# Quantizer steps from row maxima, context scores on TensorE and new instruction orders in a gated cross-attention + ternary FFN kernel

**Profile.** The page is one execution under the profiler, slowest core; times in us unless marked ns, Lnnn a source line. Parts: engine busy times, 40 slices in busy tenths (PEclk is TensorE's granted clock), DMA queues, the critical chain, the costliest instruction groups (busy, mean ns, idle before and its releaser), DMA issues.

```text
span 175.3 us, 2435 instructions
## 1 busy us (share of the span) xinstructions
PE 136.8 (78%) x699; PEld 68.2 (39%) x699; DVE 143.3 (82%) x271; ACT 104.6 (60%) x168; POOL 120.9 (69%) x183
## 2 busy tenths in 40 slices
PE   0221657750978959859899998799999999999992
PEld 0111543340334525314344444344444444444450
DVE  0149969998999999997997988999999997788631
ACT  3087798795218598676476659664548346645330
POOL 3061537999956789999889898548978886566300
PEclk9999999998599999978999999999999999999999
DMA  4999999900044449018844520471587479345733
GB/s 147 363 382 366 396 401 380 368 17 0 0 82 84 82 86 160 5 35 251 215 94 54 86 56 8 113 201 27 132 218 145 114 180 95 75 105 119 202 120 120
DMA packets 44149, 26.66 MB, mean 152 GB/s; under 512 B 34663, under 2 KB 36712, under 8 KB 44136
## 3 DMA queue, kind: packets, MB, share of 16 engines
q1 hardware_dynamic: 44128, 26.52, 56.5%
q10 hardware_dynamic: 8, 0.00, 0.0%
HBM read 13.89 MB, written 4.19 MB: 103 GB/s over the span
## 4 chain that ended last, share of the span: by engine, by line
PE 34%; POOL 25%; DVE 15%; SPq 9%; DMA 9%; issue 6%; DVEq 0%; POOLq 0%
PE ps L1193 18%; PE ps L1225 16%; DMA c_all<-in_ctx_dram 7%; POOL c_all L415 5%; POOL c_all L394 4%; SPq L256 4%; SPq L252 3%; DVE raw L918 3%; DVE h_max L923 3%; POOL xq L431 2%; POOL ln_r L408 2%; POOL raw L445 2%; POOL h_r L455 2%; DVE bn L822 2%; DMA c_all<-in_x_dram 2%
## 5 line engine op out<-in xcount | busy, mean ns | idle before, releaser
L1193 PE MATMUL ps<-w1T,xqT 128*128 128x512 f16 (+1 forms) x192 | 43.8, 381 | 6.7 <-DMA xqT<-xq 2.7
L1193 PE MATMUL ps<-w2T,xqT 128*128 128x512 f16 (+1 forms) x192 | 43.0, 376 | 6.0 <-ACT w2T L606 4.0
L1225 PE MATMUL ps<-w3T,hqT 128*128 128x512 f16 x176 | 39.8, 379 | 0.4 <-DMA hqT<-hq 0.4
L637 ACT ACTIVATE raw_room<-ps,deq 128x1408 f32<-128x1408 f32 x16 | 22.9, 1429 | 18.2 <-PE ps L1193 18.2
L646 ACT ACTIVATE junk<-raw 128x1408 f16<-128x1408 f32 x16 | 21.9, 1371 | 15.0 <-DVE raw L918 15.0
L1193 PEld LDWEIGHTS ps<-w1T,xqT 128*128 128x128 f16 x192 | 19.1, 102 | 29.4 <-issue 8.5
L1193 PEld LDWEIGHTS ps<-w2T,xqT 128*128 128x128 f16 x192 | 18.9, 101 | 27.8 <-ACT w2T L606 4.1
L918 DVE SCALAR_TENSOR_TENSOR raw<-ps,deq,raw_room 128x1408 f32<-128x1408 f32 x16 | 26.9, 1679 | 2.4 <-PE ps L1193 2.3
L463 POOL TENSOR_SCALAR hq<-raw,h_scale 128x1408 f16<-128x1408 f32 x15 | 23.4, 1563 | 6.0 <-DVE h_scale L931 5.7
L923 DVE TENSOR_REDUCE h_max<-raw 128x1 f32<-128x1408 f32 x16 | 25.7, 1606 | 0.1
L1225 PEld LDWEIGHTS ps<-w3T,hqT 128*128 128x128 f16 x176 | 17.1, 98 | 20.2 <-issue 0.8
(11 more groups left out here) (84 smaller groups left out, 184.3 us busy)
## 6 DMA issues: line engine op xcount, KB each, us to landing
c_all<-in_x_dram SPq DMA_DIRECT2D x16, 256.0 KB, 9.5
out_dram<-out_ring SPq DMA_DIRECT2D x16, 256.0 KB, 2.1
raw<-in_L_ffn_w_dram SPq DMA_DIRECT2D x4, 704.0 KB, 11.0
raw_room<-in_L_ffn_w_dram SPq DMA_DIRECT2D x3, 768.0 KB, 7.3
raw<-in_L_ffn_w_dram SPq DMA_DIRECT2D x3, 768.0 KB, 10.2
c_all<-in_ctx_dram SPq DMA_DIRECT2D x4, 256.0 KB, 9.9
raw_room<-in_L_ffn_w_dram SPq DMA_DIRECT2D x1, 512.0 KB, 5.5
raw<-in_L_ffn_w_dram SPq DMA_DIRECT2D x1, 512.0 KB, 10.3
```

Of the source, the lines that this page charges most:

```text
L637: s.activation(gate[:, t % GATES, :], ps_gate[:, 0:H], ACT.Silu, scale=deq[:, 0, t:t + 1]).then_inc(silu_done, 1)
L1193: last = m.matmul(bank[:, lo:hi], xqT[:, i % XT, k, :], wT[w][:, k, lo:hi], start=(k == 0), stop=(k == KD - 1))
L1225: last = m.matmul(ps_y[t % 2], hqT[:, t % HT, k, :], w3T[:, :, k, :], start=(k == 0), stop=(k == KH - 1))
```

**Starting point.**

- time, median of 3 (lowest to highest): 177.53 us (177.07 to 177.93)
- profiled execution: its time / its span: 177.09 / 175.3 us
- mean granted TensorE clock: 0.971
- busy: PE / VectorE / ScalarE / GpSimd: 136.8 / 143.3 / 104.6 / 120.9 us
- VectorE, the row-step, intercept and dequantizer factors (L834, L836, L839, L860, L862, L864, L870, L876): 15.1 us
- VectorE, score reductions (L807, L815): 5.4 us
- VectorE, conversion of w1 and w2 (L900): 7.5 us
- VectorE, residual add (L936), 14 tiles: 9.4 us
- GpSimd, context products (L394): 11.3 us
- GpSimd, affine of x (L415), 16 tiles: 15.5 us
- GpSimd, hidden-row floor (L454, L455, L456): 19.8 us
- busy tenths in 40 slices, DVE: 0149969998999999997997988999999997788631
- busy tenths in 40 slices, PE: 0221657750978959859899998799999999999992

**Computes.**

```python
si = einsum('bnd,d->bn', ctx, W[0, :128]); sj = einsum('bnd,d->bn', ctx, W[0, 128:])
x  = x + tanh(g_xattn) * (0.6 * sigmoid(si[:, :, None] + sj[:, None, :] + b) + 0.4 * layernorm(x))
def bitlinear(x, w):                       # EPS = 1e-5
    xn = x * rsqrt(mean(x * x) + 1e-6)
    s  = 127.0 / clip(max(abs(xn)), EPS)   # one step per row
    xq = clip(round(xn * s), -128, 127) / s
    t  = 1.0 / clip(mean(abs(w)), EPS)     # one step per weight matrix
    wq = clip(round(w * t), -1, 1) / t
    return xq @ wq.T
y  = layernorm(x)
x  = x + tanh(g_ffn) * bitlinear(silu(bitlinear(y, w1)) * bitlinear(y, w2), w3)
```

**Patch.**

- The scale of a row is now 1 / max(row max, constant floor), without the row's norm; the norm enters only the dequantizer factors. The chain of `scale_x` (four operations) becomes two that follow the row maximum at once; the hidden row's floor from its mean square on GpSimd is gone, and its norm is taken for two tiles at a time.
- The context is loaded to a place of its own (the room of `hq`), turned by TensorE in fp32 (`turn_ctx`), copied out, and both score vectors are fp32 products on TensorE (`scores`). `products`, `reduce_j` and `reduce_i` are gone, and so are the waits of the x loads for them.
- Small factors move: dequantizers and slope-mean products from VectorE to GpSimd, `th_neg` to ScalarE; the affine of tiles 1, 6, 7, 12, 13 goes to VectorE and that of 10, 11 to ScalarE; part of the conversions and residual adds goes to GpSimd, two weight evacuations to ScalarE, and two of the weight sums of w3 go from ScalarE to VectorE.
- The list of every engine and of the DMA queue is written anew (the starts of the DMA, VectorE and TensorE lists are shown).

```diff
+    HGROUPS = [(0, 2), (2, 4), (4, 6), (6, 8), (8, 10), (10, 12), (12, 14), (14, 15), (15, 16)]
+    HGROUP = [n for n, (lo, hi) in enumerate(HGROUPS) for _ in range(lo, hi)]
+    AFFINE_ACT = [6]
+    AFFINE_DVE = [1, 4, 7]
...
-    ABS_ACT = [[(0, 0, 3), (2, 6, 9), (3, 10, 11)], [(0, 0, 3), (1, 3, 6), (2, 6, 9), (3, 9, 11)], [(0, 0, 1), (1, 1, 2), (2, 2, 3), (3, 3, 4)]]
-    ABS_DVE = [[(1, 3, 6), (3, 9, 10)], [], []]
+    ABS_ACT = [[(0, 0, 3), (1, 5, 6), (2, 6, 8), (3, 10, 11)], [(0, 0, 3), (1, 3, 6), (2, 6, 9), (3, 9, 11)], [(0, 0, 1), (1, 1, 2)]]
+    ABS_DVE = [[(1, 3, 5), (2, 8, 9), (3, 9, 10)], [], [(2, 2, 3), (3, 3, 4)]]
...
-    CONV_DVE = [[0, 1, 2, 3, 4, 5], [0, 2, 4], []]
-    CONV_POOL = [[], [1, 3, 5], [0, 1, 2, 3]]
-    OUT_DVE = [[2, 4], [2, 4]]
-    OUT_ACT = [[0, 1, 3, 5], [0, 1, 3, 5]]
+    CONV_DVE = [[2, 4], [0], [0]]
+    CONV_POOL = [[0, 1, 3, 5], [1, 2, 3, 4, 5], [1, 2, 3]]
+    OUT_DVE = [[2, 4], []]
+    OUT_ACT = [[0, 1, 3, 5], [0, 1, 2, 3, 4, 5]]
...
-        ctx_sb = c_all[:, T - B:T, :].rearrange("p b (t d) -> p b t d", d=DC)
-        prod = c_all[:, T - B - 2:T - B, :].rearrange("p b (t d) -> p b t d", d=DC)
+        ctx_sb = hq[:, :, :].rearrange("p s h -> p (s h)")[:, 0:2 * T * DC].bitcast(F32).rearrange(
+            "p (b t d) -> p b t d", b=B, d=DC)
...
+        X_FLOOR = QUANT_EPS * math.sqrt(RMS_EPS * LN_EPS)
+        H_FLOOR = QUANT_EPS * math.sqrt(RMS_EPS)
...
             def load_x(i):
-                if i >= T - B - 2:
-                    sp.wait_ge(red_j, B)
-                    sp.wait_ge(si_sb, B)
                 sp.dma_start(c_all[:, i, :], x_t[i]).then_inc(x_in[i], 16)
...
+            load_ctx(0)
+            load_x(0)
+            load_w(0, 0)
+            load_w(0, 1)
             load_w(0, 2)
             load_w(0, 3)
-            load_w(0, 0)
-            load_ctx(0)
-            load_x(0)
-            load_w(0, 1)
+            load_x(1)
+            load_ctx(1)
             load_w(1, 0)
-            load_ctx(2)
-            load_x(4)
             load_w(1, 1)
             load_w(1, 2)
             load_w(1, 3)
-            load_x(1)
-            load_w(2, 2)
-            load_w(2, 0)
             load_x(2)
             load_x(3)
-            load_ctx(1)
+            load_ctx(2)
+            load_w(2, 0)
+            load_w(2, 1)
+            load_w(2, 2)
+            load_w(2, 3)
+            load_x(4)
+            load_x(5)
+            load_ctx(3)
             load_x(6)
+            load_x(7)
             load_x(8)
-            load_x(5)
-            load_w(2, 1)
-            load_ctx(3)
-            load_w(2, 3)
-            load_x(7)
             load_x(9)
+            load_x(10)
+            load_x(11)
+            load_x(12)
+            load_x(13)
+            load_x(14)
+            load_x(15)
...
-            def products(n, which):
-                if n == 0:
-                    pool.wait_ge(spread_sb, 1)
-                pool.wait_ge(ctx_ld[n], 16)
-                done, read, wide = ((prod_j, red_j, w_j), (prod_i, si_sb, w_i))[which]
-                if n >= 1:
-                    pool.wait_ge(read, n)
-                g.tensor_tensor(prod[:, which, :, :], ctx_sb[:, n, :, :], wide.unsqueeze(1).broadcast_to([P, TB, DC]),
-                                ALU.mult).then_inc(done, 1)
...
-                g.tensor_scalar(slope[:, c], ln1_r[:, c], t04[:, 0:1], 1.0, ALU.mult, ALU.add).then_inc(slopes, 1)
+                link(g.tensor_scalar(slope[:, c], ln1_r[:, c], t04[:, 0:1], 1.0, ALU.mult, ALU.add))
+                g.tensor_tensor(slope_mean[:, c], slope[:, c], ln1[:, c, 0], ALU.mult).then_inc(slopes, 1)
+            def mean_x(u):
+                lo, hi = UNITS[u]
+                c = slice(lo, hi)
+                pool.wait_ge(stats1, hi)
+                pool.wait_ge(th_negs, u + 1)
+                g.tensor_tensor(x1_mean[:, c], ln1[:, c, 0], th_neg[:, c], ALU.subtract).then_inc(x_means, 1)
...
+            def step_x(u):
                 lo, hi = UNITS[u]
                 c = slice(lo, hi)
                 pool.wait_ge(x_sq_done, hi)
+                pool.wait_ge(x_topped, u + 1)
                 link(g.tensor_scalar(x1_ve[:, c], x1_sq[:, c], (1.0 + RMS_EPS) / D, RMS_EPS * LN_EPS, ALU.mult, ALU.add))
-                g.tensor_tensor(rnorm[:, c], x1_ve[:, c], minus_half[:, 0:hi - lo], ALU.pow).then_inc(rnormed, 1)
+                link(g.tensor_tensor(rnorm[:, c], x1_ve[:, c], minus_half[:, 0:hi - lo], ALU.pow))
+                g.tensor_tensor(x_step[:, c], x_top[:, c], rnorm[:, c], ALU.mult).then_inc(x_stepped, 1)
+            def dequant_gate(u):
+                lo, hi = UNITS[u]
+                pool.wait_ge(w_scaled, 1)
+                pool.wait_ge(x_stepped, u + 1)
+                g.tensor_scalar(deq[:, 0, lo:hi], x_step[:, lo:hi], w_deq[:, 0:1], None, ALU.mult).then_inc(deq_gate, 1)
...
-            def floor_h(t):
-                c = slice(t, t + 1)
-                pool.wait_ge(h_sq_done, t + 1)
-                link(g.tensor_scalar(h_ms[:, c], h_sq[:, c], 1.0 / H, RMS_EPS, ALU.mult, ALU.add))
-                link(g.tensor_tensor(h_r[:, c], h_ms[:, c], minus_half[:, 0:1], ALU.pow))
-                g.tensor_scalar(h_floor[:, c], h_ms[:, c], h_r[:, c], QUANT_EPS / QMAX, ALU.mult,
-                                ALU.mult).then_inc(h_floored, 1)
...
+            def dequant_h(n):
+                lo, hi = HGROUPS[n]
+                c = slice(lo, hi)
+                pool.wait_ge(h_sq_done, hi)
+                pool.wait_ge(h_topped, hi)
+                if n == 0:
                     pool.wait_ge(w_scaled, 3)
-                g.tensor_scalar(h_deq[:, c], h_step[:, c], h_r[:, c], w3_deq[:, 0:1], ALU.mult,
-                                ALU.mult).then_inc(h_deq_done, 1)
...
+            def ctx_out(n):
+                act.wait_ge(ct_ps, n + 1)
+                if n >= OUTS:
+                    act.wait_ge(sj_ps, n - OUTS + 1)
+                s.activation(ctxT[:, n % OUTS, :], ps_y[1], ACT.Copy).then_inc(ct_sb[n], 1)
+            def th_neg_x(u):
+                lo, hi = UNITS[u]
+                if u == 0:
+                    act.wait_ge(t_ready, 1)
+                act.wait_ge(tanh_done, hi)
+                s.activation(th_neg[:, lo:hi], th_sum[:, lo:hi], ACT.Identity, bias=t03_all[:, 0:1],
+                             scale=t03_neg[:, 0:1]).then_inc(th_negs, 1)
+            def affine_x(i):
+                act.wait_ge(slopes, UNIT[i] + 1)
+                act.wait_ge(icepts, UNIT[i] + 1)
+                s.activation(c_all[:, i, :], c_all[:, i, :], ACT.Identity, bias=icept[:, i:i + 1],
+                             scale=slope[:, i:i + 1]).then_inc(affine_act, 1)
...
-            def reduce_j(n):
-                dve.wait_ge(prod_j, n + 1)
-                v.tensor_reduce(out=sj_col[:, n * TB:(n + 1) * TB], in_=prod[:, 0, :, :], axis=AX_X,
-                                op=ALU.add).then_inc(red_j, 1)
-            def reduce_i(n):
-                c = slice(n * TB, (n + 1) * TB)
-                if n == 0:
-                    dve.wait_ge(spread_sb, 1)
-                dve.wait_ge(prod_i, n + 1)
-                link(v.tensor_reduce(out=si_col[:, c], in_=prod[:, 1, :, :], axis=AX_X, op=ALU.add))
-                v.tensor_scalar(si_half[:, c], si_col[:, c], b_col, 0.5, ALU.add, ALU.mult).then_inc(si_sb, 1)
+            def ctx_out(n):
+                dve.wait_ge(ct_ps, n + 1)
+                if n >= OUTS:
+                    dve.wait_ge(sj_ps, n - OUTS + 1)
+                v.tensor_copy(ctxT[:, n % OUTS, :], ps_y[1]).then_inc(ct_sb[n], 1)
+            def half_scores(n):
+                dve.wait_ge(spread_sb, 1)
+                dve.wait_ge(sj_ps, n + 1)
+                v.tensor_scalar(si_half[:, n * TB:(n + 1) * TB], ps_y[0][:, SI + n * TB:SI + (n + 1) * TB], b_col, 0.5,
+                                ALU.add, ALU.mult).then_inc(si_sb, 1)
...
                 c = slice(lo, hi)
-                if u == 0:
-                    dve.wait_ge(t_ready, 1)
-                dve.wait_ge(tanh_done, hi)
-                v.tensor_scalar(th_neg[:, c], th_sum[:, c], float(N), t03_neg[:, 0:1], ALU.add, ALU.mult)
+                dve.wait_ge(th_negs, u + 1)
                 dve.wait_ge(slopes, u + 1)
-                link(v.tensor_tensor(slope_mean[:, c], slope[:, c], ln1[:, c, 0], ALU.mult))
                 v.scalar_tensor_tensor(out=icept[:, c], in0=th_neg[:, c], scalar=t03[:, 0:1], in1=slope_mean[:, c],
                                        op0=ALU.add, op1=ALU.subtract).then_inc(icepts, 1)
-                v.tensor_tensor(x1_mean[:, c], ln1[:, c, 0], th_neg[:, c], ALU.subtract)
+            def affine_x(i):
+                dve.wait_ge(slopes, UNIT[i] + 1)
+                dve.wait_ge(icepts, UNIT[i] + 1)
+                v.tensor_scalar(c_all[:, i, :], c_all[:, i, :], slope[:, i:i + 1], icept[:, i:i + 1], ALU.mult,
+                                ALU.add).then_inc(affine_dve, 1)
...
-            def scale_x(u):
```

(318 more changed lines are left out.)

484 lines of the change are left out of this document (192 added, 292 removed).

**After the run.** New time over old: 0.965, so faster.

The changed kernel takes 171.33 us (median of 4, 170.35 to 172.46) against 177.73 us before (177.07 to 178.03), a ratio of 0.965 with a 95% interval of 0.958 to 0.971: 6.4 us, or 3.6%, faster. The profiled execution took 171.08 us, with a span of 169.3 us.

A forecast was written before the change was run, and what follows sets the result against it. TensorE's products (114 us for sixteen tiles) bound it from about 120 us on; before that PE waits for VectorE and GpSimd. 177.5 - 5 (w2 earlier) - 6 (later gaps) + 1.5 (scores) = 168 us, between 161 and 176.

The forecast's parts named there:

- What bounds the kernel: Whole kernel: sixteen tiles at 7.13 us of products, 114 us, alone set the time from about 120 us on.
- About 20 us less on VectorE, nearly all where PE has holes: VectorE's list: about 20 us less of 143, nearly all where VectorE is 90% busy and PE has holes.
- 5 to 7 us of later gaps closed: From 43.5 us to the last product: 5 to 7 of some 17 us of gaps closed, chiefly near 70 us.
- w2 ready 4 to 6 us earlier: Before the first up product at 43.5 us: w2 ready 4 to 6 us earlier, entered as 5 us.
- The fp32 score work costs PE about 3 us, 1.5 us of it net: On PE: fp32 turns and score products cost about 3 us, partly in its idle time, entered as 1.5 us.
- The way to a slower result: GpSimd becomes the last link for w2 and the hidden rows, PE idles more: 181 us; slower had chance 0.11.

**Why the prediction was right, and what it had wrong.**

The forecast was 168 us, in a range of 161 to 176, with 0.85 on faster; 171.33 us was measured, with 177.73 us before. The change makes the kernel faster because it takes work off VectorE and GpSimd, and with it waits of the one for the other, while TensorE (PE in the profile) has holes that wait for them. That was shown by doing only this to the old kernel, its orders kept: the new quantizer steps alone gave 173.8 us, leaving the context products and reductions of three of the four groups out gave 170.9 us, and both gave 167.5 us, against 177.6 us. The share of each engine wasn't separated: both edits relieve both, and moving 9.8 us of small factors back to VectorE in the changed kernel, mostly off GpSimd, left its time at 171.5 us.

**What bounds the kernel.** The forecast said that sixteen tiles at 7.13 us of products (114 us) are the floor and that the rest is holes, lowered clock and turns. It held: from 120 us on both traces show PE full, and the 6.0 us between the spans are 5.4 us less of such time behind the third product and a 0.6 us earlier start of that stretch.

**About 20 us less on VectorE, nearly all where PE has holes.** Its busy time fell by 15.8 us, from 143.3 to 127.5. The durations of its instructions, added up, fell by about 20 us, as forecast, but instructions that follow one another overlap in the trace, so that removing 69 of them frees less than their sum. Inside the sum two errors cancel: the eight lines of small factors take 17.5 us in the old trace, not 15.1, and the nine operations that make the x rows grew from 12.3 to 14.5 us. The place was only about two thirds right: 10.3 us went where PE has holes, 7.5 of them between the third product and the last 49 us, and 5.5 us in those last 49 us, where PE has no hole in either kernel. VectorE now idles 15.6 us for the up products.

**5 to 7 us of later gaps closed.** Right in size: 6 us less 1.5 us for the score work were forecast, and 5.4 us, with the score work in that stretch paid, were measured. The chief place was to be near 70 us, and that hole, 2.73 us of waiting for the turned x tile and a product at 4.10 us instead of 2.54, is gone. It left out three later holes, 2.2 us behind 85 us, which the quantizer steps alone closed; with the old orders these steps were worth 3.8 us of time.

**w2 ready 4 to 6 us earlier.** This step failed. ScalarE's last copy of w2 ended at 44.54 us, not earlier than the 43.41 us before, and the first up product started at 46.94 us instead of 43.47, behind a second gate product; both kernels had three products done at 52 us. The forecast took the context load off the chain of waits, because a context load is now the first on the queue, and looked no further. That is the load of the first group; the old chain waited for the second group's, and the new one waits 9.6 us for it too, since TensorE turns it before it sums w1. Behind it GpSimd, with nine of the twelve conversions of w1 and w2, has 36.5 us of work before 52 us instead of 31.5 and ends w2's last conversion at 38.99 us instead of 37.78. TensorE's list then puts the first gate product, 4.43 us at the lowered clock (35.17 to 39.60 us), ahead of the last three turns of w2, and ScalarE's list puts a `silu` (the activation of a gate product) of 1.43 us ahead of the last copy. The x tile whose turn stands next in TensorE's list comes off GpSimd at 51.9 us. Leaving the context work out does bring an earlier start, 41.5 us with the old orders. Carried by the new lists it was lost.

**The fp32 score work costs PE about 3 us, 1.5 us of it net.** As busy time this was too low by far, and the 3 us came without a working: the turns and score products take 17.2 us of PE, in place of 2.9 us for turning the score columns. But it was placed where PE waits anyway. With three of the four groups left out, the changed kernel took 170.6 us, 0.75 us less and not clear of noise, because waits for GpSimd and VectorE filled the same place. The small net term came out roughly right in part by luck: a cost several times the forecast's met more idle time than "partly in its idle time" allowed for.

**What was missing from the sum.** The 3.3 us between 168 and 171.3 us are the early stage: of its 5 us only 0.6 came, so that 177.5 - 0.6 - 5.4 gives 171.5, with the score work already inside the 5.4. Two kernels that leave out the same context work take 167.5 us with the old orders and division of work and 170.6 us with the new. One instance of the cost is in the trace: PE waits 2.48 us for the quantized tile, and in the stretch from 52 to 60 us the granted clock is 0.57, so 3.5 us of scores and 3.8 us of the next product stand where 1.8 and 2.4 us would do. By the Trainium skill, page "TensorE: Matmul & The Clock Gate", section "Part 1: The HAM clock gate (the "warmup" mystery)", TensorE falls to half its clock when it has been idle and is given the full clock back by activity; the trace agrees, with 2.48 us of idling ahead of the slow stretch. With two conversions of w2 moved from GpSimd to VectorE, that wait vanished, the clock there was full, and the kernel took 168.6 us.

**The way to a slower result** (GpSimd as the last link) was given 181 us, and it was half there. GpSimd did become the link before 52 us, but with 118.3 us of work in all, 2.6 us less than before, and 3.6 us less in the stretch behind 52 us, it held nothing up there, and only the early stage paid.

**Left open.** How moving two conversions let PE's early products end just as the tile came is read from one trace, in which everything lay 0.8 us late from the start. Which of the moved pieces in the new lists costs the 3.0 us wasn't separated. Nor were the shares of VectorE and GpSimd, of the work taken away and of VectorE's 2.8 us of waits for GpSimd's norms, and of the x loads, which no longer wait for the context.

**What to carry to other kernels.**

When an engine that must run back to back has holes, find what takes work off the engines that it waits for, and take it from the old schedule first: relief and a new order changed together hide each other, and here the new orders and the new division of work gave back about a third of what the relief was worth. Work put on the engine that waits can be nearly free where it waits anyway, however long it looks in busy time. Relief must also be counted by stage: a third of VectorE's lay where nothing waited for it. And a wait is worth more than its length if a lowered clock stands behind it, so a list that lets products end just as their next input arrives can beat one that ends them early.

**What the hardware showed that was not expected.**

A conversion of 128x1024 fp32 to fp16 took VectorE 0.83 us and GpSimd 1.42 us where neither held the other up. Side by side they can slow each other. Lines of the changed kernel, GpSimd's two conversions and VectorE's two:

```profile
17.82 4.45 POOL L473 TENSOR_SCALAR raw_room<-raw_room,w_scale 128x1024 f16<-128x1024 f32 x2 [0.26 <-DVE w_scale L950]
17.76 0.83 DVE L959 TENSOR_SCALAR raw_room<-raw_room,w_scale 128x1024 f16<-128x1024 f32 x1
19.12 1.91 DVE L959 TENSOR_SCALAR raw_room<-raw_room,w_scale 128x1024 f16<-128x1024 f32 x1
```

GpSimd needs 4.45 us for two that otherwise take 2.8 us, and VectorE's second takes 1.91 us. So here the division of conversions over both gave less than the sum of their rates. The Trainium skill, page "SBUF — State Buffer", section "Who interferes with whom", has the two share a pair of ports that one instruction holds alone; these durations agree with it: GpSimd's excess of 1.6 us is about the length of VectorE's two conversions (0.83 us each), and VectorE's of 1.1 us is within one of GpSimd's (1.42 us).

The score products have a price that their size hides. Eight fp32 instructions with one moving column each (four products) take 1.00 us at the full clock and 1.84 us at the lowered one, about as much as the 512 columns beside them (1.10 and 2.06 us in two instructions). The 1.84 us also stand at 7.09 and 17.19 us of the changed kernel, where the granted clock is 1.00 around them, so there the granted clock and the durations don't agree, and why stays open.
